# Splitting the issue of the stack DMAs between SyncE and ScalarE

## The chip, the cores and the metric

The kernel runs on one core of a Trainium2 chip. The metric is the device time of one execution in microseconds (us); the median of three runs before the change is 575.6 us (574.79 to 577.84).

## The reference

The reference is a recommendation head over 2048 rows of 24 categorical fields, each embedded in 32 numbers:

```
idx = x + OFFSETS; e = emb[idx]                 # (2048, 24, 32)
A = relu(relu(e.mean(2) @ se_w1.T) @ se_w2.T)   # a gate per row and field
v = e * A[:, :, None]
p(t) = (t_i @ bl_W[ij] + bl_b[ij]) * t_j        # for all 276 pairs i < j
h = bn_relu(concat(p(e), p(v)) @ w1 + b1)       # 64 wide, batch norm over the rows
h = bn_relu(h @ w2 + b2)                        # 32 wide
out = sigmoid(h @ w3 + b3)
```

Nearly all the work is in the 276 pair products for both `e` and `v`, and in the contraction of their 17,664 columns with `w1`.

## The kernel before, in words

**Chunks, blocks, groups.** The 2048 rows are taken in four chunks of 512 (CB). Rows lie along the free dimension; four fields of 32 numbers make a block of 128 partitions, so there are six blocks. `EV` holds each block twice, plain (`e`) and gated (`v`). The 276 pairs are cut into 69 groups of four: "full" groups (one field with the four fields of a later block), "inner" and "mixed" ones (pairs within a block).

**Stacks.** A pair product needs its left field as a matmul operand of 128 rows: `stack[slot]` holds field i four times, in partitions 0-31 and 64-95 the high part of its numbers (a rounded fp32r value) and in 32-63 and 96-127 the low part (what the rounding left). `HL` has two slots of high and low parts of whole blocks: ScalarE writes the high part (`high`, line 691), VectorE subtracts it for the low part (`low`, line 812), and then four DMAs of 128 KB each copy the field's 32 partitions to their places in the stack (`build_stack`, line 408). There are seven stack slots. Fields are used in the order 0, 2, 3, 1, 5, 4, 6, 7, ...; field 0 serves groups 0 to 4 and 10, field 2 enters in group 5, field 3 in group 11, field 1 in group 16. 23 fields in four chunks make 92 stacks.

**TensorE.** It goes through steps in rounds of three PSUM slots: for each slot it waits until the last content was taken and fills it again (line 523 for a group's product), then it contracts the three groups before into `sums` with the weights `mlpW` (line 537). Before a field's first product it waits for its stack, `stack_in`. VectorE takes each product (line 831: plus bias, times the right field) into one of five `Q` slots. Among the steps of the first three chunks are three "rows" steps, which transpose gathered rows of the next chunk (line 492) and which ScalarE takes to `EV` (line 664), and three "gates" steps.

**The passage between chunks.** Late in a chunk (after group 63, 65 or 66) the first block of the next is split. TensorE fills groups 0, 1 and 2 of the new chunk, contracts groups 66 to 68 of the old one, and goes on with groups 3, 4 and 5. When the old chunk is fully contracted ScalarE copies half of the sums (`move_halves`, line 695), and VectorE adds the halves (line 838). Group 68 needs a "swapped" block: a DMA of 128 KB within `EV` (`swap`, line 417).

**Order and queues.** Every engine's order is written out. SyncE issues all stack DMAs, the swaps and the mixes, in one queue and in order: at a passage the first field's stack, the swap of the last block, then the stacks of fields 2, 3 and 1. ScalarE issues no DMA. The positions of splits and rows steps come from tables of group numbers (`SPLIT_AT`, `ROWS_AT`, `FIRST_SPLIT_AT`, lines 37 to 48).

Of the kernel before, what the change touches and what calls it, by code (L numbers as in the profile page):

```python
# [5 lines left out]
F32 = mybir.dt.float32  # L6
# [15 lines left out]
STACK_SLOTS = 7  # L22
# [18 lines left out]
FIRST_SPLIT_AT = (63, 65, 66)  # L41

SPLIT_AT = {6: 1, 22: 2, 34: 3, 45: 4, 54: 5}
# [107 lines left out]
def build(nc, x, emb, pair_weights, mlp_weights, biases, down, up, vectors1, vectors2, second, third, out):  # L151
    B, F = x.shape
    rows, E = emb.shape
    vocab = (rows - 1) // F
    M1, M2 = second.shape[0] // 2, second.shape[1] // 2
    NB = F // FIELDS_PER_BLOCK
    R = down.shape[1] // NB
    NCH = B // CB
    TB = CB // PARTS
    assert E * FIELDS_PER_BLOCK == PARTS and M1 == 64 and M2 == 32 and B == 4 * CB  # L160

    groups, _, NT = plan_groups(F)
    NG = len(groups)
    NPAIR = NB // 2

    users = []
    for _, parts, _ in groups:
        users += [i for i, _ in parts if i not in users]
    NU = len(users)
    first_of_field = {i: min(g for g, (_, parts, _) in enumerate(groups) if i in [a for a, _ in parts]) for i in users}  # L170
    last_of_field = {i: max(g for g, (_, parts, _) in enumerate(groups) if i in [a for a, _ in parts]) for i in users}
    last_full_of_block = {J: max([g for g, (b, _, kind) in enumerate(groups) if J in b and kind == "full"], default=None)
# [19 lines left out]
    def field_at(i, n):  # L192

        at = n * NU + users.index(i)
        return at, at % STACK_SLOTS

    def stack_landed(i, n):
        at, _ = field_at(i, n)
        return (at // STACK_SLOTS + 1) * 64

    def field_before(i, n):

        at, _ = field_at(i, n)
        return None if at < STACK_SLOTS else (users[(at - STACK_SLOTS) % NU], (at - STACK_SLOTS) // NU)

    def ev_slot(J, n):
        return (n * NB + J) % EV_BLOCKS
# [6 lines left out]
    with ExitStack() as ctx:  # L214
        def sb(name, shape, dt=F32):
            return ctx.enter_context(nc.sbuf_tensor(name, shape, dt))
# [4 lines left out]
        def sem(name):  # L221
            return ctx.enter_context(nc.semaphore(name))
# [15 lines left out]
        HL = sb("HL", [PARTS, 2, 2, 2, CB], F32R)  # L238
        stack = sb("stack", [PARTS, STACK_SLOTS, 2, CB], F32R)
# [49 lines left out]
        def acc(n):  # L289
            return sums[n % 2]  # L290
# [11 lines left out]
        def half_sums(n):  # L302

            return EV[0:M1, ev_slot(NB - 1, n), 1, :]
# [20 lines left out]
        hi_ready, lo_ready = sem("hi_ready"), sem("lo_ready")  # L325
        stack_in = [sem(f"stack_in{s}") for s in range(STACK_SLOTS)]
        swapped = [sem(f"swapped{J}") for J in range(NB)]
        mixed_in = sem("mixed_in")
        y_done, q_done, q_free = sem("y_done"), sem("q_done"), sem("q_free")
# [20 lines left out]
        def _(sp):  # L350
# [49 lines left out]
            def build_stack(i, n):  # L400
                I, r = i // 4, i % 4
                at, slot = field_at(i, n)
                sp.wait_ge(lo_ready, n * NB + I + 1)
                if at >= STACK_SLOTS:
                    before, its_chunk = field_before(i, n)
                    sp.wait_ge(y_done, its_chunk * NG + last_of_field[before] + 1)
                for q in range(4):
                    sp.dma_start(stack[q * E:(q + 1) * E, slot, :, :].bitcast(F32),  # L408
                                 HL[r * E:(r + 1) * E, I % 2, :, q % 2, :].bitcast(F32)).then_inc(stack_in[slot], 16)

            def swap(J, n):

# [16 lines left out]
            low_at = {J: g for g, J in SPLIT_AT.items()}  # L429

            build_stack(users[0], 0)
            for n in range(NCH):
                for i in users[1:4]:
                    build_stack(i, n)
                swap(0, n)
                for g in range(NG):
                    for P in range(NPAIR):
                        if g == MIX_AT[P]:
                            mix_blocks(P, n)
                    for i in users[4:]:  # L440
                        freed = last_of_field[users[users.index(i) - STACK_SLOTS]] + 1 if users.index(i) >= STACK_SLOTS else 0
                        if g == max(low_at[i // 4], freed):
                            build_stack(i, n)
                    if n < NCH - 1 and g == FIRST_SPLIT_AT[n]:
                        build_stack(users[0], n + 1)
                    for J in range(1, NB):
                        if g == max(low_at[J], last_full_of_block[J] + 1):
                            swap(J, n)
# [186 lines left out]
        def _(act):  # L635
# [11 lines left out]
            def take_rows(k, slot, n):  # L647
                if n == 0:
                    act.wait_ge(hot_used, 2 * PICK * (k + 1))
                else:  # L650
                    act.wait_ge(t_done, (n - 1) * NPAIR + k + 1)
                for J in (2 * k, 2 * k + 1):
                    if n == 1 and J < 4:

                        for c in range(W_PIECES):
                            act.wait_ge(pairW_in[c], 64)
                        act.wait_ge(up_ready, 2)
                    if block_before(J, n) is not None:
                        old, its_chunk = block_before(J, n)
                        act.wait_ge(q_done, its_chunk * NG + last_of_block[old] + 1)  # L660
                        if old == NB - 1:
                            act.wait_ge(h_ready, its_chunk + 1)
                first = ev_slot(2 * k, n)
                nc.scalar.copy(EV[:, first:first + 2, 0, :], Y[slot][:]).then_inc(en_ready, 1)  # L664

            def hidden(n):
                act.wait_ge(z_done, n + 1)
                if n == 0:
                    act.wait_ge(a_clear, 1)
                else:  # L670
                    act.wait_ge(b_done, n * NPAIR)
                nc.scalar.copy(z_of(n), hidden_even(n)).then_inc(z_even, 1)
                act.wait_ge(z_summed, n + 1)
                for q in range(2):
                    part = nc.scalar.activation(a_stack[q * E:q * E + R, :], z_of(n), ACT.Relu, scale=1.0 / E)
                part.then_inc(a_high, 1)
                act.wait_ge(a_high, n + 1)
                nc.scalar.activation(z_of(n), z_of(n), ACT.Relu, scale=1.0 / E).then_inc(a_ready, 1)

            def high(J, n):  # L680
                if J == 0:
                    act.wait_ge(vn_ready, n * NPAIR + 1)
                else:
                    act.wait_ge(vn_ready, n * NPAIR + J // 2 + 1)

                m = n * NB + J - 2
                if m >= 0:
                    for i in users:
                        if i // 4 == m % NB:
                            act.wait_ge(stack_in[field_at(i, m // NB)[1]], stack_landed(i, m // NB))  # L690
                nc.scalar.copy(HL[:, J % 2, :, 0, :], EV[:, ev_slot(J, n), :, :]).then_inc(hi_ready, 1)  # L691

            def move_halves(n):
                act.wait_ge(q_free, (n + 1) * NG)
                nc.scalar.activation(half_sums(n), acc(n)[M1:2 * M1, :], ACT.Identity, bias=vec1[M1:2 * M1, 0:1]  # L695
                                     ).then_inc(halves_moved, 1)
# [13 lines left out]
            take_rows(2, 0, 0)  # L710
            hidden(0)
            high(0, 0)
            act.wait_ge(vectors_in, 16 * 4)
            for c, (n, kind, k) in enumerate(steps):
                if kind == "rows":
                    take_rows(k, c % Y_SLOTS, n + 1)
                elif kind == "group":
                    for g, J in SPLIT_AT.items():
                        if k == max(0, g - HIGH_LEAD):
                            high(J, n)  # L720
                    if n < NCH - 1 and k == HIDDEN_AT[n]:
                        hidden(n + 1)
                    if n < NCH - 1 and k == FIRST_SPLIT_AT[n]:
                        high(0, n + 1)
                    if n and k == 0:
                        move_halves(n - 1)
            move_halves(NCH - 1)

            def take_root(layer, stat, sd, width):
# [191 lines left out]
```

## Time and profile before

| | |
|---|---|
| median of three runs | 575.6 us |
| the profiled execution, its own time | 577.46 us |
| its span, first to last instruction | 575.7 us |
| mean granted clock of TensorE | 0.937 |
| TensorE busy | 512.6 us, 89% |
| VectorE busy | 449.6 us, 78% |
| ScalarE busy | 74.3 us, 13% |
| GpSimd busy | 289.9 us, 50% |
| stack DMAs | 368 of 128 KB, all from SyncE |

Busy times are shares of the span; instructions that issue DMAs are not counted as busy. "PEclk" or the granted clock is a share of full speed: 1.00 is 2.4 GHz, 0.50 is 1.2 GHz. A line such as "[1.72 <-DMA stack<-HL]" says that the engine had stood still for 1.72 us and that a stack DMA ended it.

### The profile page before, as it was taken

How to read it: one execution, taken by the hardware profiler on the slowest of the kernel's cores; microseconds unless marked ns; L12 is line 12 of the kernel's file. 1: busy time of each engine (PE TensorE's matmuls, PEld its weight loads, DVE VectorE, ACT ScalarE, POOL GpSimd, SP SyncE). 2: the span in 40 equal slices, each digit the busy share in tenths (PEclk: the TensorE clock that was granted, in tenths of full speed). 3: DMA queues.
4: the chain of work that ended last, by engine and by line, in shares of the span. 5: the costliest groups of instructions: out<-in, count | busy, mean ns of one | idle time of the engine just before them, and what ended most of it. 6: DMA issues, size and time to landing. Idle time of an engine off the chain costs nothing.

```text
span 575.7 us, 6900 instructions
## 1 busy us (share of the span) xinstructions
PE 512.6 (89%) x2482; PEld 215.8 (37%) x2482; DVE 449.6 (78%) x418; ACT 74.3 (13%) x83; POOL 289.9 (50%) x296
## 2 busy tenths in 40 slices
PE   4776582999999999999999799999998899999973
PEld 1222132434444334344444334444443344444420
DVE  4796354887888988888889777897888798899852
ACT  3402212101002102010012012001110100000014
POOL 6787774277777777777777777774000000000000
PEclk9868785899999999999999989999999899999995
DMA  6777837854555586545557455364672862656800
GB/s 155 195 168 147 156 120 234 189 111 112 132 135 130 131 203 145 123 117 129 134 129 202 103 131 154 82 153 114 135 163 62 188 147 50 143 120 155 180 22 1
DMA packets 49295, 77.70 MB, mean 135 GB/s; under 512 B 14514, under 2 KB 22122, under 8 KB 48110
## 3 DMA queue, kind: packets, MB, share of 16 engines
q1 hardware_dynamic: 40046, 72.53, 52.6%
q0 software_dynamic: 9216, 4.74, 4.3%
q8 instruction: 20, 0.33, 0.2%
q14 instruction: 13, 0.11, 0.1%
HBM read 14.30 MB, written 0.01 MB: 25 GB/s over the span
## 4 chain that ended last, share of the span: by engine, by line
PE 78%; DMA 9%; DVE 7%; SPq 3%; issue 2%; ACT 1%; DVEq 0%
PE sums L537 42%; PE Y L523 27%; DMA mlpW<-in_emb 7%; PE Y L591 3%; DVE Q L831 2%; DMA EV<-EV 2%; PE sums L501 2%; PE Y L492 1%; SPq L408 1%; PE Y L510 1%; SPq L364 1%; DVE HL L782 1%; PE Y L628 1%; DVE EV L806 1%; DVE HL L812 1%
## 5 line engine op out<-in xcount | busy, mean ns | idle before, releaser
L831 DVE SCALAR_TENSOR_TENSOR Q<-Y,pair_bias,EV 128x1024 f32<-128x1024 f32 x264 | 324.5, 1277 | 66.8 <-PE Y L523 39.5
L479 POOL DMA_INDIRECT nat<-in_emb,xs x288 | 288.4, 1001 | 103.8 <-issue 87.2
L537 PE MATMUL sums<-Q,mlpW 128*64 128x512 f32 x1104 | 261.4, 606 | 0.0
L523 PE MATMUL Y<-stack,pairW 128*128 128x512 f32 x624 | 178.1, 420 | 16.9 <-issue 7.5
L523 PEld LDWEIGHTS Y<-stack,pairW 128*128 128x128 f32 x624 | 109.9, 191 | 116.8 <-issue 76.5
L537 PEld LDWEIGHTS sums<-Q,mlpW 128*64 128x64 f32 x1104 | 71.0, 137 | 141.1 <-issue 128.2
L591 PE MATMUL Y<-HL,mlpW 125*32 125x512 bf16 x576 | 45.0, 479 | 18.4 <-DVE HL L782 18.4
L691 ACT CAST HL<-EV 128x1024 fp32r<-128x1024 f32 x24 | 25.2, 1048 | 175.9 <-DMA stack<-HL 149.7
L782 DVE TENSOR_SCALAR HL<-Q,H 125x2048 bf16<-125x2048 f16 x48 | 33.6, 755 | 2.9 <-PE Y L591 2.6
L591 PEld LDWEIGHTS Y<-HL,mlpW 125*32 125x32 bf16 x576 | 17.0, 116 | 45.3 <-DVE HL L782 25.4
L664 ACT COPY EV<-Y 128x1024 f32<-128x1024 f32 x12 | 12.2, 1015 | 147.7 <-PE Y L492 123.6
L812 DVE TENSOR_TENSOR HL<-EV,HL 128x1024 fp32r<-128x1024 f32 x24 | 29.1, 1214 | 0.0
L769 DVE TENSOR_TENSOR mlpW<-mlpW 125x1024 f32<-125x1024 f32 x6 | 7.3, 1222 | 19.8 <-DMA mlpW<-in_emb 19.8
L831 DVE SCALAR_TENSOR_TENSOR Q<-Y,pair_bias,mix 128x1024 f32<-128x1024 f32 x12 | 15.3, 1277 | 4.2 <-PE Y L523 4.2
L644 ACT CAST Q<-Y 125x1024 f16<-125x1024 f32 x12 | 12.1, 1012 | 42.5 <-PE Y L574 42.5
L806 DVE SCALAR_TENSOR_TENSOR EV<-Y,EV 128x1024 f32<-128x1024 f32 x12 | 14.4, 1216 | 2.1 <-PE Y L510 2.1
L695 ACT ACTIVATE EV<-sums,vec 64x512 f32<-64x512 f32 x4 | 2.7, 684 | 96.4 <-PE sums L537 96.4
L510 PE MATMUL Y<-a_stack,gate_up 128*128 128x512 f32 x24 | 9.1, 480 | 6.2 <-DVE a_stack L800 4.9
L501 PE MATMUL sums<-EV,gate_down 128*3 128x512 f32 x48 | 12.6, 603 | 0.3 <-ACT EV L664 0.3
L574 PE MATMUL Y<-H 24*125 24x512 f16 x24 | 9.3, 471 | 4.0 <-DVE mlpW L771 2.1
L492 PE MATMUL Y<-ident,nat 128*128 128x128 f32 x72 | 9.6, 276 | 0.3 <-DVE Q L831 0.3
L492 PEld LDWEIGHTS Y<-ident,nat 128*128 128x128 f32 x72 | 8.1, 140 | 3.9 <-issue 2.4
(51 smaller groups left out, 73.1 us busy)
## 6 DMA issues: line engine op xcount, KB each, us to landing
stack<-HL SPq DMA_DIRECT2D x368, 128.0 KB
mix<-EV SPq DMA_DIRECT2D x24, 256.0 KB
nat<-in_emb,xs POOLq DMA_INDIRECT x288
mlpW<-in_mlp_weights SPq DMA_DIRECT2D x3, 1088.0 KB, 6.3
EV<-EV SPq DMA_DIRECT2D x24, 128.0 KB, 2.4
mlpW<-in_emb SPq DMA_DIRECT2D x6, 500.0 KB
pairW<-Q SPq DMA_DIRECT2D x8, 320.0 KB, 9.5
pairW<-EV SPq DMA_DIRECT2D x8, 320.0 KB, 15.0
```

The lines of the kernel that those rows point to most:

```text
L479: nc.gpsimd.indirect_dma_start(nat[:, nat_slot(J, n), t, r * E:(r + 1) * E], None, emb, bass.IndirectOffsetOnAxis(ap=xs[:, n * TB + t, f:f ...
L492: mm = nc.tensor.transpose(Y[slot][:, J % 2, t * PARTS:(t + 1) * PARTS], nat[:, nat_slot(J, n), t, :], ident[:])
L501: mm = nc.tensor.matmul(to, gate_down[:, J, :], EV[:, ev_slot(J, n), 0, :], start=(k == 0), stop=(k == NPAIR - 1))
L510: mm = nc.tensor.matmul(Y[slot][:, J % 2, :], gate_up[:, J * PARTS:(J + 1) * PARTS], a_stack[:], start=True, stop=True)
L523: mm = nc.tensor.matmul(Y[slot][:, s, :], pairW[:, tile * PARTS:(tile + 1) * PARTS], stack[:, field_at(i, n)[1], s, :], start=(k == 0), st ...
L537: mm = nc.tensor.matmul(acc(n)[s * M1:(s + 1) * M1, :], mlpW[:, g, s, :], Q[:, where, s, :], start=(g == 0), stop=(g == NG - 1))
L591: mm = nc.tensor.matmul(Y[slot][r * E:(r + 1) * E, J % 2, :], part[:, at:at + E], hots[(J * PICK + k) % HOT_SLOTS][:, r * CB:(r + 1) * CB] ...
L691: nc.scalar.copy(HL[:, J % 2, :, 0, :], EV[:, ev_slot(J, n), :, :]).then_inc(hi_ready, 1)
L782: nc.vector.tensor_scalar(hots[at % HOT_SLOTS], spread_x[J % SPREAD_SLOTS], row_names[:, k:k + 1], None, ALU.is_equal).then_inc(hot_ready, 1)
L806: nc.vector.scalar_tensor_tensor(out=EV[:, first:first + 2, 1, :], in0=Y[slot][:], scalar=0.0, in1=EV[:, first:first + 2, 0, :], op0=ALU.m ...
L812: nc.vector.tensor_tensor(HL[:, J % 2, :, 1, :], EV[:, ev_slot(J, n), :, :], HL[:, J % 2, :, 0, :].bitcast(F32), ALU.subtract).then_inc(lo ...
L831: nc.vector.scalar_tensor_tensor(out=Q[:, at % Q_SLOTS, :, :], in0=Y[slot][:], scalar=pair_bias[:, g:g + 1], in1=second, op0=ALU.add, op1= ...
```

## The change

SyncE issues only the two DMAs of a field's high parts (q = 0 and 2). The two of the low parts (q = 1 and 3) are issued by ScalarE on its own queue, from a new function `build_stack_low`, which waits for the same two things as SyncE: the block's low part, and the stack slot. The four DMAs count up the same semaphore as before. The calls stand in ScalarE's order by the same group numbers as SyncE's.

```
@@ SyncE, build_stack
-                for q in range(4):
+                for q in (0, 2):
                     sp.dma_start(stack[q * E:(q + 1) * E, slot, :, :].bitcast(F32),
-                                 HL[r * E:(r + 1) * E, I % 2, :, q % 2, :].bitcast(F32)).then_inc(stack_in[slot], 16)
+                                 HL[r * E:(r + 1) * E, I % 2, :, 0, :].bitcast(F32)).then_inc(stack_in[slot], 16)
@@ ScalarE
+            def build_stack_low(i, n):
+                I, r = i // 4, i % 4
+                at, slot = field_at(i, n)
+                act.wait_ge(lo_ready, n * NB + I + 1)
+                if at >= STACK_SLOTS:
+                    before, its_chunk = field_before(i, n)
+                    act.wait_ge(y_done, its_chunk * NG + last_of_field[before] + 1)
+                for q in (1, 3):
+                    nc.scalar.dma_start(stack[q * E:(q + 1) * E, slot, :, :].bitcast(F32),
+                                        HL[r * E:(r + 1) * E, I % 2, :, 1, :].bitcast(F32)).then_inc(stack_in[slot], 16)
...
             high(0, 0)
+            for i in users[0:4]:
+                build_stack_low(i, 0)
             act.wait_ge(vectors_in, 16 * 4)
+            low_at = {J: g for g, J in SPLIT_AT.items()}
...
                         high(0, n + 1)
+                    for i in users[4:]:
+                        freed = last_of_field[users[users.index(i) - STACK_SLOTS]] + 1 if users.index(i) >= STACK_SLOTS else 0
+                        if k == max(low_at[i // 4], freed):
+                            build_stack_low(i, n)
+                    if n < NCH - 1 and k == FIRST_SPLIT_AT[n]:
+                        build_stack_low(users[0], n + 1)
                     if n and k == 0:
                         move_halves(n - 1)
+                        for i in users[1:4]:
+                            build_stack_low(i, n)
```

ScalarE's order at the passage from one chunk to the next, before the change. L678 ends the gate work for the next chunk, the first L691 is the high part of its block 0, L695 is the copy of the halves, the second L691 the high part of block 1, L664 takes rows.

```order
L678 ACTIVATE EV<-EV 3x512
L691 CAST HL<-EV 128x2x512
L695 ACTIVATE EV<-sums,vec 64x512
L691 CAST HL<-EV 128x2x512
L664 COPY EV<-Y 128x2x512
```

The same place in the changed kernel, where L702 is a low part's DMA and L707 the copy of the halves.

```order
L678 ACTIVATE EV<-EV 3x512
L702 DMA stack<-HL 32x2x512 x8
L691 CAST HL<-EV 128x2x512
L702 DMA stack<-HL 32x2x512 x2
L707 ACTIVATE EV<-sums,vec 64x512
L702 DMA stack<-HL 32x2x512 x6
L691 CAST HL<-EV 128x2x512
L702 DMA stack<-HL 32x2x512 x6
L664 COPY EV<-Y 128x2x512
```

The two DMAs of field 0 stand ahead of the copy of the halves; the six of fields 2, 3 and 1 stand behind it and ahead of the high part of block 1; six more (fields 5, 4 and 6) stand ahead of the rows.

ScalarE's order in the first chunk, before the change: the high parts of blocks 0 and 1, then rows, a high part and rows.

```order
L691 CAST HL<-EV 128x2x512 x2
L664 COPY EV<-Y 128x2x512
L691 CAST HL<-EV 128x2x512
L664 COPY EV<-Y 128x2x512
L691 CAST HL<-EV 128x2x512 x3
```

The same place in the changed kernel.

```order
L691 CAST HL<-EV 128x2x512
L702 DMA stack<-HL 32x2x512 x8
L691 CAST HL<-EV 128x2x512
L702 DMA stack<-HL 32x2x512 x6
L664 COPY EV<-Y 128x2x512
L702 DMA stack<-HL 32x2x512 x2
L691 CAST HL<-EV 128x2x512
L664 COPY EV<-Y 128x2x512
```

Eight DMAs have come between the two first high parts, and six between the high part of block 1 and the first rows.

SyncE's queue at the passage, before the change: L417 is a swap, L426 a mix; the first row here holds the last stack of the old chunk and the first stack of the new one.

```order
L408 DMA stack<-HL 32x2x512 x8
L417 DMA EV<-EV 32x1024
L408 DMA stack<-HL 32x2x512 x12
L417 DMA EV<-EV 32x1024
L426 DMA mix<-EV 64x1024 x2
```

The same place in the changed kernel.

```order
L408 DMA stack<-HL 32x2x512 x4
L417 DMA EV<-EV 32x1024
L408 DMA stack<-HL 32x2x512 x6
L417 DMA EV<-EV 32x1024
L426 DMA mix<-EV 64x1024 x2
```

The queue's order is the same; ahead of the swap stand half as many stack DMAs.

## Rows read from the trace of the kernel before

**Rows 1.** The page: busy time of each engine; the chain by engine
```profile
PE 512.6 (89%) x2482; PEld 215.8 (37%) x2482; DVE 449.6 (78%) x418; ACT 74.3 (13%) x83; POOL 289.9 (50%) x296
...
PE 78%; DMA 9%; DVE 7%; SPq 3%; issue 2%; ACT 1%; DVEq 0%
```

**Rows 2.** Waits: engine, tile, line, releaser: us in total, times, longest
```profile
DVE Q L831 <- DMA EV<-EV: 9.8, 3, 3.8
...
PE Y L523 <- issue: 7.5, 1, 7.5
...
PE Y L523 <- DMA stack<-HL: 5.9, 3, 3.7
```

**Rows 3.** Chain of waits, second passage: start us, us, what
```profile
323.18 0.58 SPq L408
...
325.79 3.12 DMA EV<-EV
```

**Rows 4.** Timeline of TensorE, second passage: start us, us, instructions [idle before]
```profile
327.70 1.16 PE L523 MATMUL Y<-stack,pairW 128*128 128x512 f32 x4 [1.72 <-DMA stack<-HL]
330.28 1.22 PE L523 MATMUL Y<-stack,pairW 128*128 128x512 f32 x2 [1.42 <-DVE Q L831]
331.43 5.11 PE L537 MATMUL sums<-Q,mlpW 128*64 128x512 f32 x12
336.47 1.67 PE L523 MATMUL Y<-stack,pairW 128*128 128x512 f32 x6
```

**Rows 5.** Timeline of SyncE's queue and of TensorE, start of first chunk
```profile
94.83 10.33 SPq L408 DMA_DIRECT2D stack<-HL  x16
...
99.37 5.86 PE L523 MATMUL Y<-stack,pairW 128*128 128x512 f32 x12 [7.52 <-issue]
```

**Rows 6.** Lines 408 and 695: min/median/max ns, first and last start
```profile
L408 SPq DMA_DIRECT2D stack<-HL x368: 585/597/1591, 94.8 to 545.7; - x184
...
L695 ACT ACTIVATE EV<-sums,vec x4: 684/684/685, 218.3 to 557.5; 64x512 f32<-64x512 f32 x4
```

**Rows 7.** Stretches: length, busy of PE, PEld, DVE, ACT, POOL, clock, DMA share, GB/s
```profile
98.00:99.00 1.00, 0.00 (x0) 0.00 (x0) 0.00 (x0) 0.00 (x0) 0.00 (x0) 0.50 0.89 213
...
330.00:331.00 1.00, 0.72 (x2) 0.50 (x2) 1.00 (x2) 0.00 (x0) 0.69 (x2) 0.50 0.90 188
```

**Rows 8.** Timeline of TensorE, first and third passage
```profile
212.89 1.16 PE L523 MATMUL Y<-stack,pairW 128*128 128x512 f32 x4 [0.45 <-DMA stack<-HL]
214.81 0.73 PE L523 MATMUL Y<-stack,pairW 128*128 128x512 f32 x2 [0.76 <-DVE Q L831]
215.48 2.79 PE L537 MATMUL sums<-Q,mlpW 128*64 128x512 f32 x12
218.20 1.65 PE L523 MATMUL Y<-stack,pairW 128*128 128x512 f32 x6
...
224.06 1.09 PE L492 MATMUL Y<-ident,nat 128*128 128x128 f32 x8 [0.35 <-DVE Q L831]
...
448.43 3.06 PE L523 MATMUL Y<-stack,pairW 128*128 128x512 f32 x6 [3.70 <-DMA stack<-HL]
451.42 3.16 PE L537 MATMUL sums<-Q,mlpW 128*64 128x512 f32 x12
454.51 1.65 PE L523 MATMUL Y<-stack,pairW 128*128 128x512 f32 x6
```

**Rows 9.** Timeline of ScalarE, second passage
```profile
336.60 0.68 ACT L695 ACTIVATE EV<-sums,vec 64x512 f32<-64x512 f32 x1 [22.57 <-PE sums L537]
```

**Rows 10.** Timeline of VectorE, ScalarE and TensorE, first chunk
```profile
107.93 1.22 DVE L812 TENSOR_TENSOR HL<-EV,HL 128x1024 fp32r<-128x1024 f32 x1
...
110.01 1.01 ACT L664 COPY EV<-Y 128x1024 f32<-128x1024 f32 x1 [14.93 <-PE Y L492]
...
112.63 2.14 PE L523 MATMUL Y<-stack,pairW 128*128 128x512 f32 x8
```

**Rows 11.** Timeline of SyncE's queue while the pair weights are spread
```profile
56.20 3.33 SPq L375 DMA_DIRECT2D pairW<-Q  x2
```

## The prediction

> **What bounds the kernel now.** I read the busy times and the chain first: TensorE is busy for 89% of the span and carries 78% of the chain that ended last [rows 1]. From about 100 us on it works through groups in batches of three: it fills the three PSUM slots (two matmuls to a full group, line 523), then contracts the three groups before (12 matmuls, line 537), and each stretch in which it stands still there adds to the time unless a later wait shrinks. So I went to the list of waits for what holds it that the change touches. There is little: 5.9 us in 3 waits for a stack transfer, and 7.5 us before its first stack product; beside these VectorE waits 9.8 us in 3 waits for the small swap transfer, which has to queue behind stack transfers [rows 2]. All of it lies at four places: the start of the first chunk, and the three passages from one chunk to the next. In mid-chunk no stack is late. I then read these four places in order of time.
>
> **The chain of one passage**, from the second chunk to the third [rows 3]: the first field's low part is ready at about 323.16; SyncE issues four stack DMAs from 323.18 and only then the swap, at 325.79, which lands 3.12 us later, at 328.91, and releases VectorE. TensorE meanwhile waits 1.72 us for the four DMAs, which have landed at 327.70, and 1.42 us for VectorE [rows 4]. The first chunk starts the same way: issue at 94.83, first product at 99.37 [rows 5]. So four DMAs take 4.52 to 4.54 us from the first issue to landing. An issue takes 0.597 us [rows 6], with the gap before the next 0.64 (16 of them in 10.33 us [rows 5]); hence n DMAs from one queue land about 1.95 + 0.64 n us after the first issue begins.
>
> **What the change removes.** 184 of 368 issues leave SyncE. At each of the four places SyncE issues two DMAs instead of four before the swap, and ScalarE issues the other two at the same time: it is idle there, its high part is done and it waits for the low part as SyncE does. If the transfers themselves had room, stack and swap would land two issues earlier, 2 x 0.64 = 1.3 us. The other end comes from the DMA engines. While SyncE issues alone they are already 0.89 busy at 213 GB/s [rows 7]. Stretched to full use, 213/0.89 is 239 GB/s; four DMAs of 131 kB then take 2.2 us against 2.55 now (4 x 0.64), a gain of 0.36 us. The engines are the nearer row, so I take 0.5 us at each place: 4 x 0.5 = **-2.0 us**, between -1.4 and -5.2.
>
> The Trainium skill speaks against the change here. SBUF — State Buffer, "Door 1: The DMA port swizzle (why `[64,N]` ≈ `[32,N]`)", says that a range of 32 partitions reaches only 8 of 16 ports, for which it gives an asymptote of about 218 GB/s; DMA: Bandwidth & Descriptors, "Issuing engines are not separate DMA queues", says that a second issuer saves issue time alone. The source is one 32-partition range for all four DMAs. By that rule they would take 2.4 us and the gain would be 0.15 us at a place, 0.6 us in all, instead of 2.0; the rate of 213 GB/s agrees with it.
>
> **What it adds on ScalarE's order.** ScalarE takes its work strictly in order. At a passage its new order is: high part of the next chunk's first block, the low DMAs of the first field, the copy of the halves (line 695 before), and only then the low DMAs of fields 2, 3 and 1. The copy waits until the last three groups of the old chunk are contracted, and all six DMAs behind it now wait too. Before, SyncE began with them right after the swap, at about 326.4 at this passage [rows 3], some 11 us before the copy was done (336.60 + 0.68 [rows 6, 9]), since it waits for no contraction. Who needs them: field 2 enters in group 5, the third fill of the batch that TensorE begins as the contraction ends: at 218.20, 336.47 and 454.51, six matmuls in 1.65 us, for groups 3, 4 and 5 [rows 4, 8]. So group 5 is due 1.07 us after the contraction's end. ScalarE starts the copy 0.13 us after that end (336.60 [rows 9]), the copy takes 0.684 [rows 6], then two DMAs land 1.95 + 1.28 = 3.23 us later: 0.13 + 0.68 + 0.03 + 3.23 = 4.07 us after the end. TensorE stands still for 4.07 - 1.07 = 3.0 us, with the contraction of groups 0 to 2 queued behind it. VectorE works on, so the little wait for it one batch later (0.35 us at 224.06 [rows 8]) goes away. Net 2.65 us, three times: **+8.0 us**. If the sequencer issues while the copy still runs, the stall is 2.3 us and the term 5.9; if ScalarE's issue takes as long as the longest of line 408, 1.59 us [rows 6], twice 1.0 us more, it is 3 x 4.65 = 13.9.
>
> The next high part follows these six DMAs, 6 x 0.64 = 3.9 us later than before. It is then ready about when VectorE, itself held back by the stall, asks for it, so I add nothing; its excess is inside the upper bound.
>
> **The rows step.** In the first two chunks the step that gathers rows stands before group 8. ScalarE now issues six low DMAs (fields 5, 4, 6) as soon as the low part of block 1 is ready, and takes the rows after them. In the first chunk: low part ready at 107.93 + 1.22 = 109.15, six issues to 113.0, rows taken at 114.0 instead of 111.0; TensorE needs the slot after two of the fills that begin at 112.63, at 113.7 [rows 10]. That is 0.3 us. In the second the stall above covers it. But twice six DMAs at once are more than the engines drain. A row shows what happens then: two transfers to pairW were issued in 3.33 us, 1.67 each instead of 0.6 [rows 11]. Were ScalarE's issues stretched to 1.2 us each, the step would cost 3.7 and 3.3 us in the two chunks. For ScalarE's own issue the trace has no row; I take SyncE's 0.6 and, for some stretching, **+0.7 us** in all, between 0 and 7.
>
> **The clock.** TensorE's granted clock fell to its lower level (1.2 GHz, 0.50 in the rows) after waits of 1.72 and 1.42 us, and stood there at 330 [rows 4, 7]; 12 contractions took 5.11 us instead of 2.79 and two products 1.22 instead of 0.73, together 2.8 us. At the third passage it cost 1.8 us: six matmuls in 3.06 instead of 1.65, twelve in 3.16 instead of 2.79, after 3.70 us of idling. At the first, waits of 0.45 and 0.76 us left it at 2.4 GHz [rows 8]. Three new stalls of 3.0 us each are of the size that lowered it; each would cost some 2.3 us, 6.9 in all. At two passages it is low just before anyway and may merely stay or fall once more. I count half: **+3.4 us**, between -4.6 (the old drops go and no new one comes) and +6.9.
>
> **Sum.** -2.0 + 8.0 + 0.7 + 3.4 = +10.1 us. The profiled execution took 577.5 us (span 575.7), so it would become 587.6; it lies 1.9 us above the median of the runs, 575.6. The forecast for the median is **585.7 us**, 1.8% slower, its own range 580 to 592.
>
> **Rivals.**
> - *Stall without clock.* Both queues run side by side at full gain and no new drop of the clock comes: -5.2 + 8.0 + 0.3 = +3.1, 578.7 us. For it: a wait of 1.2 us in all did nothing at the first passage. Against: 3.70 us did.
> - *Faster.* At the second and third passage, transfers that land 1.3 us earlier leave waits too short to lower the clock. That gives back 2.8 + 1.8 = 4.6 us, on top of 5.2 for the earlier landings; the stalls at group 5 stand at their lower bound, 5.9 net. Sum -3.9, 571.7 us. It decides itself where the new gap at group 5 (2.3 us) does not lower the clock, while 1.72 and 1.42 us within four did before. That speaks strongly against it.
> - *The stall is hidden.* TensorE's lost time is won back in the chunk, since VectorE runs ahead into free Q slots and later waits vanish; or ScalarE's DMAs land much faster than SyncE's. Time as before, 575.6 us. Against: TensorE carries 78% of the chain [rows 1], and beside 0.35 us a passage no wait follows that could shrink.
> - *Stretched issues.* Two queues fill up and each ScalarE issue takes 1.2 us or more: rows steps 7.0, stalls 3 x (2.65 + 1.2) = 11.6, clock 5, nothing gained: +23.6, 599 us. For it: the pairW issues, and the busy share of 0.9 with one queue. Against: 16 stack issues in a row were not stretched.
>
> **Chances.** A change of 0.5%, 2.9 us, is what a measurement of this kernel can tell from none. Forecast 0.52, stall without clock 0.17 (it sits at the edge, so half of it counts as no change), faster 0.08, hidden 0.10, stretched 0.13. Slower 0.74, same 0.18, faster 0.08. The range, 575 to 595, takes in the lesser stall and much of the stretched case.
>
> **What would show it.** In the changed profile: three waits of TensorE at line 523 for ScalarE's stack DMAs, about 3 us each, starting some 1.1 us after the contraction of the old chunk ends; ScalarE's copy of the halves directly ahead of six issues; granted clock 0.50 behind at least one of these gaps; the first product 0.2 to 1.3 us nearer to its low part than 4.5 us; 184 issues on each queue. The forecast is wrong if group 5 starts without a wait, if ScalarE's issues are far from 0.6 us, or if the landings at the four places come much earlier than 0.5 us.

## The result, and the profile after

The changed kernel is slower: 594.1 us (median of 4 runs, 592.92 to 595.97), a ratio to the kernel before of 1.0284, 95% interval 1.0239 to 1.0328, or 16.3 us of 575.6. The plain difference of the two medians is 18.5 us, 3.2%, at the upper end of that interval. The forecast was 585.7 us; the result is 0.9 us inside the range of 575 to 595 and outside the forecast's own range of 580 to 592. The profiled execution took 595.97 us, its span is 594.2.

The page of the changed kernel, busy times and chain:

```profile
PE 515.2 (87%) x2482; PEld 216.2 (36%) x2482; DVE 450.2 (76%) x418; ACT 74.8 (13%) x83; POOL 286.6 (48%) x296
...
PE 74%; DMA 11%; DVE 7%; ACTq 2%; issue 2%; ACT 2%; SPq 2%; DVEq 0%
```

The work is that of [rows 1]; in the chain TensorE's share has fallen by 4 points, the DMAs' has risen by 2, and ScalarE's queue has come in with 2. The waits that answer to [rows 2], and one that was not there:

```profile
PE Y L523 <- DMA stack<-HL: 12.7, 5, 4.3
DVE Q L854 <- DMA EV<-EV: 9.5, 3, 4.1
PE Y L523 <- issue: 7.8, 1, 7.8
...
PE Y L523 <- ACT EV L664: 5.3, 2, 3.4
```

TensorE now waits 12.7 us in five waits for a stack instead of 5.9 in three, and 5.3 us in two waits for ScalarE to take rows. VectorE's wait for the swap has not moved (9.5 against 9.8). The two lines of stack issues, to be held against line 408 in [rows 6] (min/median/max ns):

```profile
L702 ACTq DMA_DIRECT2D stack<-HL x184: 592/818/1840, 97.1 to 561.0; - x184
L408 SPq DMA_DIRECT2D stack<-HL x184: 585/639/1972, 97.1 to 562.8; - x184
```

An issue costs 0.6 us at least on either engine, but on both it is often stretched, on ScalarE in the median to 0.82. The timeline of TensorE, all waits for ScalarE's work or a stack from the first chunk on:

```profile
119.77 2.08 PE L523 MATMUL Y<-stack,pairW 128*128 128x512 f32 x4 [3.39 <-ACT EV L664]
121.77 3.68 PE L537 MATMUL sums<-Q,mlpW 128*64 128x512 f32 x8
...
229.96 0.71 PE L523 MATMUL Y<-stack,pairW 128*128 128x512 f32 x2 [2.16 <-DMA stack<-HL]
...
241.17 1.32 PE L523 MATMUL Y<-stack,pairW 128*128 128x512 f32 x4 [1.91 <-ACT EV L664]
242.42 3.45 PE L537 MATMUL sums<-Q,mlpW 128*64 128x512 f32 x8
...
342.01 1.17 PE L523 MATMUL Y<-stack,pairW 128*128 128x512 f32 x4 [1.93 <-DMA stack<-HL]
...
352.83 0.70 PE L523 MATMUL Y<-stack,pairW 128*128 128x512 f32 x2 [2.16 <-DMA stack<-HL]
...
463.68 2.72 PE L523 MATMUL Y<-stack,pairW 128*128 128x512 f32 x6 [4.32 <-DMA stack<-HL]
...
472.87 0.71 PE L523 MATMUL Y<-stack,pairW 128*128 128x512 f32 x2 [2.12 <-DMA stack<-HL]
473.51 4.49 PE L537 MATMUL sums<-Q,mlpW 128*64 128x512 f32 x12
```

The three fills "x2" with 2.16, 2.16 and 2.12 us before them are group 5 at the three passages; the two fills with 3.39 and 1.91 us before them are the third slot behind the rows step. The other two are the first stack's waits, 1.72 and 3.70 us before [rows 4, 8].

**Where the time went.** The starts of TensorE's line 523 span 99.4 [rows 5] to 551.7 us before and 102.0 to 570.2 after: 468.2 us instead of 452.3, 15.9 more. Of these the waits at group 5 are 6.4 us, less the 1.2 that VectorE's waits one batch later had cost before and cost no more, 5.3; the waits for rows are 5.3. The rest is the clock. Right behind the first wait for rows it stood at its lower level (columns as in [rows 7]):

```profile
120.00:122.00 2.00, 2.00 (x6) 1.17 (x8) 0.07 (x1) 0.00 (x0) 1.41 (x2) 0.50 0.51 113
```

There four matmuls of line 523 took 2.08 us where four take 1.20, eight contractions 3.68 instead of 1.94 and four of line 501 1.34 instead of 1.03, 2.9 us; behind the second 1.6, behind the third group 5 1.7 (4.49 against 2.79). Against that, the old stretches of low clock at the second and third passage cost 3.2 us instead of 4.6. Together 4.8. The landings at the passages cancel: TensorE waits 0.2 and 0.6 us more for the first stack at the second and third, and 0.7 us less for stack and VectorE at the first. That makes 15.4 of the 15.9 us; the first chunk's stack, ahead of this stretch, landed 0.3 us later.

The first product also comes 2.6 us later in this profile, 2.3 of it before the first stack issue, where the change does nothing; in the profiles below that issue lies anywhere from 95.3 to 99.6 us. That is why comparisons below rest on ratios of repeated runs, and on single profiles only within the stretch from the first product on. The kernel before, run again beside the experiments, took 578.4 to 578.7 us in the median, so a time in us is to be held against that and not against 575.6.

### The profile page after: what moved, and what is told of

It reads as the page before. It is cut to its first block, busy times and chain, and to the rows that moved or that the text cites. A ratio compares the mean times of both kernels' runs of the same rounds, so it can differ in the third digit from the quotient of the medians.

```text
span 594.2 us, 6985 instructions
## 1 busy us (share of the span) xinstructions
PE 515.2 (87%) x2482; PEld 216.2 (36%) x2482; DVE 450.2 (76%) x418; ACT 74.8 (13%) x83; POOL 286.6 (48%) x296
## 2 busy tenths in 40 slices
DMA packets 49296, 77.71 MB, mean 131 GB/s; under 512 B 14514, under 2 KB 22122, under 8 KB 48110
## 3 DMA queue, kind: packets, MB, share of 16 engines
q10 hardware_dynamic: 14720, 24.13, 18.5%
## 4 chain that ended last, share of the span: by engine, by line
PE 74%; DMA 11%; DVE 7%; ACTq 2%; issue 2%; ACT 2%; SPq 2%; DVEq 0%
PE sums L537 41%; PE Y L523 26%; DMA mlpW<-in_emb 7%; ACTq L702 2%; PE Y L591 2%; DMA stack<-HL 2%; DVE Q L854 2%; PE sums L501 2%; DMA EV<-EV 1%; PE Y L492 1%; DVE HL L805 1%; PE Y L510 1%; SPq L364 1%; DVE mlpW L794 1%; PE Y L628 1%
## 5 line engine op out<-in xcount | busy, mean ns | idle before, releaser
L479 POOL DMA_INDIRECT nat<-in_emb,xs x288 | 285.1, 990 | 116.6 <-issue 86.6
L537 PE MATMUL sums<-Q,mlpW 128*64 128x512 f32 x1104 | 265.3, 614 | 0.0
L523 PE MATMUL Y<-stack,pairW 128*128 128x512 f32 x624 | 179.3, 421 | 28.4 <-DMA stack<-HL 12.7
L591 PE MATMUL Y<-HL,mlpW 125*32 125x512 bf16 x576 | 42.9, 462 | 22.5 <-DVE HL L805 22.5
L691 ACT CAST HL<-EV 128x1024 fp32r<-128x1024 f32 x24 | 25.1, 1047 | 230.0 <-issue 154.9
L664 ACT COPY EV<-Y 128x1024 f32<-128x1024 f32 x12 | 12.2, 1014 | 122.4 <-PE Y L492 38.9
L707 ACT ACTIVATE EV<-sums,vec 64x512 f32<-64x512 f32 x4 | 2.7, 685 | 86.3 <-PE sums L537 86.3
```

Source lines behind the costliest of these rows:

```text
L479: nc.gpsimd.indirect_dma_start(nat[:, nat_slot(J, n), t, r * E:(r + 1) * E], None, emb, bass.IndirectOffsetOnAxis(ap=xs[:, n * TB + t, f:f ...
L523: mm = nc.tensor.matmul(Y[slot][:, s, :], pairW[:, tile * PARTS:(tile + 1) * PARTS], stack[:, field_at(i, n)[1], s, :], start=(k == 0), st ...
L537: mm = nc.tensor.matmul(acc(n)[s * M1:(s + 1) * M1, :], mlpW[:, g, s, :], Q[:, where, s, :], start=(g == 0), stop=(g == NG - 1))
L591: mm = nc.tensor.matmul(Y[slot][r * E:(r + 1) * E, J % 2, :], part[:, at:at + E], hots[(J * PICK + k) % HOT_SLOTS][:, r * CB:(r + 1) * CB] ...
```

## The experiments

**1. The copy of the halves last.** Theory: the order behind the copy makes the wait at group 5.

```
                     if n and k == 0:
-                        move_halves(n - 1)
                         for i in users[1:4]:
                             build_stack_low(i, n)
+                        move_halves(n - 1)
```

> The changed kernel (594.1 us) with one edit: at the passages ScalarE issues the low DMAs of fields 2, 3 and 1 ahead of the copy of the halves, not behind it. Theory A (the wait at group 5 comes from the order behind the copy): the three waits of 2.1 to 2.2 us at group 5 go, and with them the low clock behind the third; time 594.1 - 3 x 2.4 - 1.7 = 585 us, between 584 and 588. Theory B (the stall is only where it shows, and TensorE would lose this time anyway, for instance to the slow landing of the first stack): within 1.5 us of 594. Theory C (issues stretched by the engines are the cause everywhere): the six issues fall into the time when SyncE issues its own six, both stretch, and the wait at group 5 stays at 1 us or more: 590 us.

Measured: 1.0238 of the kernel before (1.0200 to 1.0276). The waits at group 5 are gone, as A said, but only 0.46% (2.7 us) came back, not 9 us; the interval overlaps that of the changed kernel, so the ratios alone hardly show even this gain. In the profile line 523's starts span 100.1 to 565.1 us, 465.0, where the changed kernel has 468.2. The timeline of TensorE in this run, at the rows step of the second chunk and at the third passage:

```profile
238.68 2.08 PE L523 MATMUL Y<-stack,pairW 128*128 128x512 f32 x4 [3.81 <-ACT EV L664]
240.69 3.68 PE L537 MATMUL sums<-Q,mlpW 128*64 128x512 f32 x8
...
461.11 2.90 PE L523 MATMUL Y<-stack,pairW 128*128 128x512 f32 x6 [4.59 <-DMA stack<-HL]
463.94 4.03 PE L537 MATMUL sums<-Q,mlpW 128*64 128x512 f32 x12
```

The second wait for rows is 3.81 us now instead of 1.91. The two places are eleven microseconds apart in the second chunk: a TensorE that was held up at group 5 arrives later at the rows step and waits less there. That accounts for 1.9 us. VectorE's small waits behind group 5 are back (1.2 us), and the waits at the first groups of the three passages are 1.2 us longer, among them 4.59 instead of 4.32. The low clock behind the third group 5 is gone (1.7 us), but with less low clock behind the first rows step, more behind the second, and 4.03 instead of 3.30 us for the contractions at the third passage, the clock gave back 1.0 us in all.

**2. Rows first.** The other place alone.

```
+                        at_group = max(low_at[i // 4], freed)
+                        if at_group == 6 and n < 2:
+                            at_group = 8
-                        if k == max(low_at[i // 4], freed):
+                        if k == at_group:
                             build_stack_low(i, n)
```

> The changed kernel with one edit: in the first two chunks ScalarE issues the low DMAs of fields 5, 4 and 6 after it has taken the rows at group 8, not before. Theory A (rows step): the waits of 3.39 and 1.91 us for the rows and the low clock behind them go, about 6.6 + 3.3 - 0.7 = 9 us: 585 us, between 584 and 587. Theory B (what is lost there is the engines' limit, and TensorE waits elsewhere for late stacks instead): 591 us or more, with new waits for stacks at field 5.

Measured: 1.0126 (1.0061 to 1.0190); 1.6% or 9.1 us came back, as theory A had it; line 523's starts span 459.0 us, 9.2 less than in the changed kernel. No wait for rows is left, and no new one. The first wait at group 5 is as long as before but now has low clock behind it:

```profile
222.11 0.71 PE L523 MATMUL Y<-stack,pairW 128*128 128x512 f32 x2 [2.17 <-DMA stack<-HL]
222.75 4.49 PE L537 MATMUL sums<-Q,mlpW 128*64 128x512 f32 x12
```

**3. Both edits.**

> Both edits together: the low DMAs stay on ScalarE's queue, but nothing that TensorE waits for stands behind them. Theory A (the whole loss is two places in ScalarE's order): 594.1 - 9 - 9 = 576 us, between 574.5 and 578, the time of the kernel before. If two queues by themselves cost something (engines that serve two queues at 186 to 197 GB/s instead of 201 to 213, stretched issues in mid-chunk): 579 us or more. If the earlier landing that was forecast (0.5 us at four places) exists: 573.5 us or less.

Measured: 1.0034 (1.0007 to 1.0061), 2.0 us above the kernel before. Line 523's starts span 102.1 to 554.5 us, 452.4, where the kernel before has 452.3. So with the low DMAs still on ScalarE's queue, 92 stacks long, 2.5 of the 2.84% are gone: two places in ScalarE's order are nearly the whole loss. Going from experiment 2 to 3, the order at the passages is worth 0.92%, 5.3 us, with the clock behind it; by the two intervals it is some 1 to 9 us. ScalarE's issues are no shorter here than in the changed kernel; no wait of TensorE that the changed kernel added is left:

```profile
L702 ACTq DMA_DIRECT2D stack<-HL x184: 592/874/2091, 97.3 to 545.3; - x184
```

The 2.0 us that remain are not explained in full. The first stack landed 4.88 us after its first issue (97.27 to 102.15) against 4.54 before, which is 0.3; the rest lies outside the stretch that the profile compares.

**4. The first field only.** ScalarE issues the low DMAs of field 0 of each chunk, 8 in all; SyncE all others. The cut shows SyncE's side; ScalarE's calls for the other fields are taken out.

```
-                for q in (0, 2):
+                for q in ((0, 2) if i == users[0] else range(4)):
...
```

> ScalarE issues the low DMAs of the first field only (8 DMAs in all, at the chunk starts); SyncE issues all others, as before the change. It measures the landing term alone. As forecast (0.5 us earlier at four places): 573.6 us. If the transfers had room (1.3 us each, and the clock stays up at two passages): 566 to 570 us. If what the changed kernel shows holds (4.75 to 5.08 us from first issue to landing instead of 4.52): 576 to 577.5 us, because ScalarE's two DMAs share the engines with the swap and the followers that SyncE issues 1.3 us earlier.

Measured: 1.0009 (0.9974 to 1.0044), so the forecast gain of 2.0 us, 0.9965, is just outside the interval. The second passage (SyncE's and ScalarE's queue, then TensorE, from three timelines):

```profile
324.82 1.23 SPq L408 DMA_DIRECT2D stack<-HL  x2
```

```profile
324.83 1.50 ACTq L702 DMA_DIRECT2D stack<-HL  x2
```

```profile
329.51 1.16 PE L523 MATMUL Y<-stack,pairW 128*128 128x512 f32 x4 [1.88 <-DMA stack<-HL]
331.78 0.74 PE L523 MATMUL Y<-stack,pairW 128*128 128x512 f32 x2 [1.11 <-DVE Q L847]
```

Two and two are issued in 1.5 us instead of four in 2.5, and they land 4.69 us after the first, where four from one queue took 4.52 [rows 3, 4]. Issuing side by side brought no earlier landing. The clock did not fall at this passage here, behind waits of 1.88 us for the stack and 1.11 for VectorE, while it fell behind 1.72 and 1.42 in the kernel before.

**5. The high parts early.** If the landing is set by how much moves after the low part is ready, not by who issues it, ScalarE can help in another way. Built on the kernel before:

```
+            def first_high_parts(n):
+                act.wait_ge(hi_ready, n * NB + 1)
...
+                for q in (0, 2):
+                    nc.scalar.dma_start(...)      # field 0, high part, right behind high(0, n)
...
-                for q in range(4):
+                for q in ((1, 3) if i == users[0] else range(4)):
                     sp.dma_start(
```

> The kernel before, in which ScalarE issues the two high DMAs of the first field of each chunk right behind its own high part, without waiting for the low part; SyncE then issues only the two low DMAs ahead of the swap. Nothing else is on ScalarE's queue. If a stack lands late because four transfers start only at the low part, two of them now are out of the way: landing 3.2 to 3.5 us after the first low issue instead of 4.5, at the four chunk starts, 4 x 1.1 = 4.4 us, and perhaps 2 us of low clock at two passages: 0.990 of the time before, between 0.985 and 0.994. If the landing depends on something else than the number of transfers behind the low part: 0.998 to 1.002.

Measured: 0.9885 (0.9841 to 0.9929), faster than the kernel before by 6.6 us. SyncE's queue and TensorE at the second passage:

```profile
322.88 1.22 SPq L408 DMA_DIRECT2D stack<-HL  x2
324.21 0.56 SPq L417 DMA_DIRECT2D EV<-EV  x1
```

```profile
326.12 1.16 PE L523 MATMUL Y<-stack,pairW 128*128 128x512 f32 x4 [0.42 <-DMA stack<-HL]
328.64 0.73 PE L523 MATMUL Y<-stack,pairW 128*128 128x512 f32 x2 [1.37 <-DVE Q L844]
329.31 2.79 PE L537 MATMUL sums<-Q,mlpW 128*64 128x512 f32 x12
```

Two DMAs land 3.24 us after the first issue: the 1.95 + 0.64 n of the prediction with n = 2 gives 3.23. And after waits of 0.42 and 1.37 us the twelve contractions took 2.79 us, not 5.11 as in [rows 4]: 2.3 us of the gain at this passage is clock. That the shorter waits kept the clock up is likely and not shown, since it stayed up in experiment 4 as well. The shorter waits themselves are 3.0 us over the three passages, and the first product comes 1.3 us sooner behind the first issue (3.22 us instead of 4.54).

**6. The swap as well.** As 5, and ScalarE issues each chunk's last swap as soon as group 65 is multiplied.

```
+                    if k == last_full_of_block[NB - 1] + 1:
+                        act.wait_ge(lo_ready, (n + 1) * NB)
+                        act.wait_ge(q_done, n * NG + k)
+                        nc.scalar.dma_start(...).then_inc(swapped[NB - 1], 16)
```

> As the run with the early highs, and ScalarE also issues the last block's swap in each chunk, as soon as group 65 is multiplied, instead of SyncE behind the first field's stack. VectorE's waits of 2.6, 3.4 and 3.8 us for the swap should go or nearly so. Chunk starts 4.4 us; at the three passages TensorE then waits for the stack alone: another 0 to 1.7 us each, and the clock does not fall at the second (2.8 us): 0.983 of the time before, between 0.978 and 0.989. If the swap was not what ended the passage: as the run with the early highs.

Measured: 0.9865 (0.9809 to 0.9920), inside the expected range and within the interval of experiment 5. VectorE's waits for the swap fell from 9.8 us to 1.4 (2.5 in experiment 5), so the swap was by then no longer what ended most passages; whether it adds anything is not decided.

**7 and 8. Runs of 4 KB.** HL is ordered so that a high or a low part is one run of 4 KB per partition, in the changed kernel (7) and in the one before (8).

```
-                nc.scalar.copy(HL[:, J % 2, :, 0, :], EV[:, ev_slot(J, n), :, :])
+                nc.scalar.copy(HL[:, J % 2, 0, :, :], EV[:, ev_slot(J, n), :, :])
```

> The changed kernel with another order inside HL: a field's high part lies in one run of 4 KB per partition, its low part in another, instead of two runs of 2 KB each. The stack DMAs move the same bytes between the same partitions in half as many pieces. Theory A (what stretches the issues is the number of pieces that a queue can hold): ScalarE's issue of 818 ns median and 1840 longest falls to about 600 and under 1100, the waits of 3.39 and 1.91 us for the rows go, 1.014 of the time before. Theory B (it is the bytes: engines and ports drain 190 to 210 GB/s whatever the pieces): issues stretched as now, 1.028.

> The kernel before with the same order inside HL. It says what the pieces cost without a second queue. Theory A: DMA share of the stack transfers falls well below 0.89 at the same 205 GB/s; a stack still lands 4.3 to 4.5 us after the first issue, since SyncE's issue of 0.64 us sets the pace: 0.996 to 1.000 of the time before. Theory B: share and time as before, 1.000.

Measured: 1.0213 (1.0170 to 1.0256) and 0.9952 (0.9924 to 0.9979). ScalarE's stack issues in run 7, then SyncE's in run 8:

```profile
L702 ACTq DMA_DIRECT2D stack<-HL x184: 514/736/2034, 96.8 to 557.1; - x184
```

```profile
L408 SPq DMA_DIRECT2D stack<-HL x368: 507/591/1277, 96.3 to 542.8; - x184
```

The packets on the page of run 7 (49,296 on that of the changed kernel):

```profile
DMA packets 37521, 77.71 MB, mean 132 GB/s; under 512 B 14515, under 2 KB 22123, under 8 KB 36335
```

The shortest issue fell from 0.59 to 0.51 us, so part of an issue's price is per piece. ScalarE's longest did not fall in run 7 (2034 ns); SyncE's longest in run 8 did, from 1591 to 1277 ns. The busy share did not fall and the rate did not rise; run 8, while the first stacks go out (columns as in [rows 7]):

```profile
98.00:99.00 1.00, 0.00 (x0) 0.00 (x0) 0.00 (x0) 0.00 (x0) 0.00 (x0) 0.50 0.92 209
99.00:100.00 1.00, 0.00 (x0) 0.00 (x0) 0.00 (x0) 0.00 (x0) 0.00 (x0) 0.50 0.87 197
```

0.92 busy at 209 GB/s with half the pieces, against 0.89 at 213. Theory A's fall of the share did not come in run 8; in run 7 ScalarE's median issue went to 0.74 us and not to the 0.6 of theory A, so B is nearer for the stretching. The gains are small: run 7's interval overlaps that of the changed kernel, with waits for rows of 2.62 and 1.33 us instead of 3.39 and 1.91, and run 8's takes in the 0.996 to 1.000 of its theory A, with the first product 4.30 us behind the first issue.

**9. Early highs, swap, and runs of 4 KB.**

> The version with the early highs and ScalarE's swap (0.9865 of the kernel before), and HL ordered in runs of 4 KB (0.9952 by itself). If the two gains add, because one shortens what starts behind the low part and the other each transfer of it: 0.982, between 0.978 and 0.987. If both buy the same microsecond at the passages: 0.986 to 0.988.

Measured: 0.9851 (0.9786 to 0.9915), 569.3 us where the kernel before had 578.4 beside it. Its ratio is the lowest of all versions, but the interval holds 0.9865 as well, so that the gains add is not shown.

**10. SyncE later.** Built on the changed kernel; SyncE holds back its high DMAs of fields 5, 4 and 6 until group 8 is multiplied (ScalarE's order is untouched). The wait works in all four chunks.

```
+                        at_group = max(low_at[i // 4], freed)
+                        if at_group == 6 and n < 2:
+                            at_group = 9
+                        if g == at_group:
+                            sp.wait_ge(q_done, n * NG + 9)
                             build_stack(i, n)
```

> The changed kernel, in which SyncE issues the high DMAs of fields 5, 4 and 6 only when group 8 is multiplied, so that ScalarE's six low DMAs ahead of the rows run without company. Theory A (ScalarE's issues are stretched because twelve transfers come in at twice the rate at which they drain): the six are issued in 3.9 us with none above 0.7 us, the wait for the rows falls from 3.39 and 1.91 us to 0.3 us and none, and the low clock behind them goes: 1.012 to 1.016 of the kernel before, instead of 1.028. Theory B (ScalarE's queue issues slower than SyncE's by itself): waits and 1.028 stay.

Measured: 1.0196 (1.0141 to 1.0252). The six issues ahead of the rows on ScalarE's queue, in the changed kernel and then in this one:

```profile
111.76 6.52 ACTq L702 DMA_DIRECT2D stack<-HL  x6
```

```profile
114.23 3.84 ACTq L706 DMA_DIRECT2D stack<-HL  x6
```

TensorE in this run, where line 527 is the former 523 and 541 the former 537:

```profile
119.56 1.20 PE L527 MATMUL Y<-stack,pairW 128*128 128x512 f32 x4 [0.70 <-ACT EV L668]
...
226.94 0.70 PE L527 MATMUL Y<-stack,pairW 128*128 128x512 f32 x2 [2.11 <-DMA stack<-HL]
227.57 4.49 PE L541 MATMUL sums<-Q,mlpW 128*64 128x512 f32 x12
```

Alone, ScalarE issues six in 3.84 us, 0.64 each: the figure taken in the prediction. With SyncE beside it the same six take 6.52. So the stretching is the company, not ScalarE's queue. The wait for rows is 0.70 us and the second is gone. The time fell by 0.9%, 5 us, less than expected: the 4.6 us of waits for rows are saved, but the low clock that is gone behind them came at other places, behind the first group 5 (the 4.49 us row) and for longer at the second and third passage, where twelve contractions took 4.71 and 5.25 us instead of 3.90 and 3.30.

## Why the prediction was right in part

*Landing of the first stack, -2.0 us: no gain, some 0.3 us of loss.* This step failed. It took the engines' busy share of 0.89 for room of a tenth and set the least gain at 1.4 us. There was no gain: first issue to first product took 4.75 us at the second passage, 4.86 in the first chunk and 5.08 at the third passage, against 4.52, 4.54 and 4.47. The room was there and was used. In the first chunk, from the first issue to the first product, and over the 8 us that begin 2 us after the first issue, the kernel before and then the changed one:

```profile
94.83:99.37 4.54, 0.00 (x0) 0.03 (x1) 0.00 (x0) 0.25 (x1) 0.00 (x0) 0.50 0.64 144
96.83:104.83 8.00, 5.32 (x11) 3.12 (x12) 4.06 (x4) 0.00 (x0) 0.00 (x0) 0.55 0.90 205
```

```profile
97.10:101.96 4.86, 0.00 (x0) 0.03 (x1) 0.00 (x0) 0.00 (x0) 0.00 (x0) 0.50 0.70 163
99.10:107.10 8.00, 4.62 (x11) 2.65 (x11) 3.75 (x4) 1.05 (x1) 0.00 (x0) 0.60 0.96 217
```

With two queues the share rose from 0.90 to 0.96 and the rate from 205 to 217 GB/s. (One microsecond among the eight reads 303; without it the mean is some 205, so the rate is not lower, and how much higher is less sure.) But the four transfers landed later while more bytes moved: 163 GB/s for 4.86 us are 0.79 MB, against 0.65 MB before. The surplus belongs to the followers, the next transfers in the queues, which start sooner than behind four issues of one queue and share the engines with the first four. That fits experiment 4, where ScalarE has no followers and SyncE's alone suffice for a landing 0.17 us later, and experiment 5, where nothing is issued beside SyncE's two and they land on time. How the engines divide themselves between the queues no run shows.

The Trainium skill, DMA: Bandwidth & Descriptors, "Issuing engines are not separate DMA queues", has the DMAs of all issuers on the same engines, and by that rule, with the rate that the prediction cites beside it, the gain had been put at 0.6 us; experiment 4, with 1.0009, is nearer to it than to the 2.0 us of the sum.

*Group 5, +8.0 us: right mechanism and place, 5.3 measured.* The wait was 2.1 to 2.2 us instead of 3.0, because ScalarE's queue does not wait for the copy to end. The chain of waits at the first passage, and below it ScalarE's timeline there:

```profile
226.78 0.59 ACTq L702
...
227.40 2.43 DMA stack<-HL
```

```profile
226.72 0.68 ACT L707 ACTIVATE EV<-sums,vec 64x512 f32<-64x512 f32 x1 [13.40 <-PE sums L537]
226.78 3.91 ACTq L702 DMA_DIRECT2D stack<-HL  x6
```

The first issue starts 0.06 us after the copy has begun, 0.62 before it ends; this case was given as the lower bound (2.3 us, 5.9 net). The last landing is 229.82, 3.04 us after the first issue. The difference between experiments 2 and 3, 5.3 us, agrees, but it is loose (1 to 9 us) and holds the clock too. In experiment 1 the wait for rows grew by 1.9 us as the wait at group 5 went: in the second chunk the two places are not two separate costs.

*Rows step, +0.7 us: mis-sized, 5.3 measured.* The mechanism, the place and the price of a stretched issue (1.2 us, 3.7 and 3.3 us for the two chunks) stood in the text, and the value was set near the unstretched end because 16 issues in a row from one queue had not been stretched. The row taken as a sign of stretching, 1.67 us for an issue to pairW [rows 11], is of larger transfers, so it does not compare with the 0.6 us of a 128 KB one:

```profile
pairW<-Q SPq DMA_DIRECT2D x8, 320.0 KB, 9.5
```
The chain of waits shows the six issues ahead of the rows:

```profile
111.76 0.60 ACTq L702
...
112.39 0.62 ACTq L702
...
113.05 0.67 ACTq L702
...
113.75 1.40 ACTq L702
...
115.19 1.33 ACTq L702
...
116.55 1.73 ACTq L702
```

Three go out at 0.6 to 0.7 us and the next three at 1.3 to 1.7. A transfer of 131 kB at 205 GB/s takes 0.64 us, so the late issues come at twice that or more, as they would if two full queues took turns; experiment 10 shows the company to be the cause, not this mechanism. One queue at 0.64 us an issue was just at the pace at which the engines drain, and its issues were seldom stretched (597 ns in the median, 1591 at most [rows 6]). Two queues ask for twice that pace. The prediction said that twice six DMAs at once are more than the engines drain, and gave it 0.7 us of a range up to 7.

*Clock, +3.4 us: 4.8 measured.* Which gap lowers it could not be told beforehand and cannot be now. In the changed kernel and experiments 2, 7 and 10 there are twelve waits of 2.0 to 2.4 us at group 5; behind six of them the clock was low (third passage of the changed kernel, first of experiment 2, first and third of 7 and of 10), behind six it was not. The waits for rows, 3.39 and 1.91 us, both lowered it; those of 1.33 us in run 7 and 0.70 in experiment 10 did not. That 4.8 came near 3.4 is partly luck: half of three drops at group 5 was counted, and the 4.8 are one drop there and two behind the rows, which the term did not look at.

*Sum.* 10.1 us forecast, 15.7 found term by term in the profile, 16.3 by the ratio of the runs and 18.5 by their medians. The terms are -2.0, 8.0, 0.7, 3.4 against 0.3, 5.3, 5.3, 4.8; that group 5 was put too high hid part of the other misses. So the direction and the two places were right, and that the time fell inside the range owes something to errors that cancel. Of its own signs of being wrong one came in part: ScalarE's issues were to be near 0.6 us and are 0.82 in the median. Of the rivals, stretched issues had the right mechanism for the rows but too large a price for the rest; the hidden stall falls, since group 5 waits at each passage, though in the second chunk it hides part of the wait for rows, and so do the stall without clock and the faster case, since the clock fell behind three new waits.

## What to carry to other kernels

Before a second queue is given half of the DMAs, compare the pace of one queue with the pace of the engines: here one issue of 128 KB took 0.64 us, and so does its transfer at the 205 GB/s that one queue reached. A second issuer raised the rate by 6% at most, landed nothing that was waited for sooner, and made issues two to three times as long where both had many to issue. An engine that also computes pays for that with whatever stands behind the issues, so a DMA goes neither behind a wait that its reader does not share nor in a bunch ahead of work that is waited for. What did pay was to start transfers earlier: two of the four moved before the low part was ready, 1.2% for eight DMAs on ScalarE's queue.

## What the runs showed of the hardware

- ScalarE's issue of a DMA costs what SyncE's does, 0.59 us at least, and the queue issues while ScalarE computes (issue at 226.78, copy from 226.72 to 227.40).
- With 32-partition transfers two queues moved 217 GB/s at a busy share of 0.96 over 8 us, one queue 205 at 0.90; still the first four transfers landed 0.2 to 0.6 us later with two.
- Six issues of ScalarE took 3.84 us alone and 6.52 us while SyncE issued beside it.
- An issue of a 128 KB transfer got 0.08 us shorter at its shortest with half the pieces (0.59 to 0.51); the rate stayed.
- Waits of 2.0 to 2.4 us of TensorE at group 5 had the clock at 1.2 GHz behind them in six of twelve cases.
